# Layer 2's sum over sixteen channels: one strided tensor_reduce on VectorE in place of four halving additions on GpSimd

### What is the reference?

```python
e = stack([tbl_f[ids[:, f]] for f in range(39)], axis=1)     # 512 x 39 x 16
xk = x0 = e
for idx, (W, b) in enumerate(layers):                        # 3 layers, W: 39 x fk x 128
    z = relu(einsum('bhd,bkd,hks->bsd', x0, xk, W) + b)      # 512 x 128 x 16
    if idx != 2:
        xk = z[:, :64, :]
        direct.append(z[:, 64:, :])
    else:
        direct.append(z)                                     # layer 2: all 128
logit = sum(concatenate(direct, axis=1), axis=-1)            # sum over the 16 channels
h = concatenate([logit, dense_ctx], axis=1)
y = relu(relu(h @ W_top1 + b_top1) @ W_top2 + b_top2) @ W_top3
```

### What was edited?

The fold of layer 2 leaves GpSimd's program. VectorE sums the chunk's sixteen channels in one tensor_reduce, which reads direct[1] with the channel innermost (a stride of 32 elements) and writes 32 values to each of 128 partitions of logits. In phase p it stands in layer 1, behind the product of group 2, and sums chunk p-1; the last two chunks are summed behind the last products. ScalarE's wait before it overwrites direct[1] now counts these reductions, and the top network waits for them too. Layers 0 and 1 are still folded on GpSimd.

```diff
--- before.py
+++ after.py
@@ -69,7 +69,7 @@
 
 def tower(nc, A, fields, out):
     fp32, fp32r, i32 = mybir.dt.float32, mybir.dt.float32r, mybir.dt.int32
-    ALU, ACT = mybir.AluOpType, mybir.ActivationFunctionType
+    ALU, ACT, AXIS = mybir.AluOpType, mybir.ActivationFunctionType, mybir.AxisListType
     RELU = ACT.Relu
 
     with ExitStack() as ctx:
@@ -207,7 +207,7 @@
         SPLIT_NO = {x: n for n, x in enumerate(x for x in EACH if x[2] in SPLIT[x[0]])}
         STACK_NO = {x: n for n, x in enumerate(x for x in STEPS if x[0])}
         FOLDED = [(0, 0), (1, 0), (0, 1), (0, 2), (1, 1)]
-        FOLDED += [x for p in range(1, CHUNKS + 1) for x in ((2, p - 1), (0, p + 2), (1, p + 1)) if x[1] in IN]
+        FOLDED += [x for p in range(1, CHUNKS + 1) for x in ((0, p + 2), (1, p + 1)) if x[1] in IN]
         FOLD_NO = {x: n for n, x in enumerate(FOLDED)}
         PART_AT = {(layer, t): n for n, (layer, t) in enumerate((m, t) for m in range(3) for t in split_tiles(m))}
         WHOLE_AT = {(m, t): n for m in range(3) for n, t in enumerate(whole_tiles(m))}
@@ -354,8 +354,8 @@
             def fold(layer, c):
 
                 n = FOLDS * FOLD_NO[layer, c]
-                part = (slice(0, KEEP), slice(KEEP, PART), slice(0, PART))[layer]
-                column = layer // 2
+                part = (slice(0, KEEP), slice(KEEP, PART))[layer]
+                column = 0
                 src, width = direct[column], N // 2
                 own_done()
                 pool.wait_ge(d_ready[layer], c + 1)
@@ -391,7 +391,6 @@
                     own_done()
                     gather(p + 4)
                     landed(p + 4)
-                fold(2, p - 1)
                 if p + 1 in IN:
                     stack_part(1, p + 1)
                 if p + 2 in IN:
@@ -623,6 +622,12 @@
                     product(0, c, g, rot[0:m, tiles[0]:tiles[-1] + 1, :], left[0:m, None, :].to_broadcast([m, len(tiles), N]))
                     lows(LAG)
 
+            def sum_top(c):
+
+                dve.wait_ge(d_ready[2], c + 1)
+                nc.vector.tensor_reduce(logits[:, 1, c * SUB:(c + 1) * SUB], direct[1][:, :].rearrange("p (d b) -> p b d", b=SUB),
+                                        AXIS.X, ALU.add).then_inc(d_free[2], 1)
+
             def fields_layer(layer, c):
                 b, x = c % 2, xk[layer - 1]
                 dve.wait_ge(x_ready[layer - 1], 2 * (c + 1))
@@ -633,6 +638,8 @@
                     tiles = tiles_of(layer, g)
                     product(layer, c, g, bc[b][:, tiles[0]:tiles[-1] + 1, :], x[:, None, :].to_broadcast([PART, len(tiles), N]))
                     lows(LAG)
+                    if layer == 1 and c >= 2 and g == 2:
+                        sum_top(c - 2)
                 n = STACK_NO[layer, c]
                 if n:
                     dve.wait_ge(stack_low, n)
@@ -645,9 +652,11 @@
                 else:
                     layer0(c)
             lows(-2)
+            sum_top(CHUNKS - 2)
             dve.wait_ge(top_high, 1)
             lower = slice(DENSE_AT[2], DENSE_AT[2] + DENSE)
             nc.vector.tensor_tensor(wt1_parts[lower, :, :], wt1_dense[lower, :, :], wt1_parts[lower, :, :], ALU.subtract).then_inc(top_parts, 1)
+            sum_top(CHUNKS - 1)
 
         @block.tensor
         def _(pe):
@@ -732,9 +741,8 @@
             for m in range(H1 // PART):
                 nc.tensor.matmul(h1_banks[m][:, :], wt1_parts[:, m, :], dense_parts[:, :], start=True, stop=False)
             for at, width, last in ((0, BATCH - SUB, False), (BATCH - SUB, SUB, True)):
-                pe.wait_ge(folded, FOLDS * (FOLD_NO[2, CHUNKS - 1 if last else CHUNKS - 2] + 1))
-                if not last:
-                    pe.wait_ge(folded, FOLDS * (FOLD_NO[1, CHUNKS - 2] + 1))
+                pe.wait_ge(d_free[2], CHUNKS if last else CHUNKS - 1)
+                pe.wait_ge(folded, FOLDS * (FOLD_NO[1, CHUNKS - 1 if last else CHUNKS - 2] + 1))
                 for m in range(H1 // PART):
                     for t in range(2):
                         ins = nc.tensor.matmul(h1_banks[m][:, at:at + width], wt1[:, t, m * PART:(m + 1) * PART], logits[:, t, at:at + width],
```

### What did one profiled run look like?

The page is one execution under the profiler, slowest core; times in us unless marked ns, Lnnn a source line. Parts: engine busy times, 40 slices in busy tenths (PEclk is TensorE's granted clock), DMA queues, the critical chain, the costliest instruction groups (busy, mean ns, idle before and its releaser), DMA issues.

```text
span 674.9 us, 6021 instructions
## 1 busy us (share of the span) xinstructions
PE 638.7 (95%) x1878; PEld 350.3 (52%) x1878; DVE 588.5 (87%) x550; ACT 253.3 (38%) x331; POOL 314.3 (47%) x392
## 2 busy tenths in 40 slices
PE   0777899999999999999999999999999999999998
PEld 0334455555555555555555555555555555555554
DVE  0258598999999999999999999999999999999950
ACT  1122324444444344343344443443433434433322
POOL 6775655436455453546364454536364132122320
PEclk9999699999999999999999999999999999999999
DMA  9689826985757759393857568583948476090200
GB/s 199 171 257 347 236 97 200 286 323 140 259 181 217 246 151 311 73 336 85 317 139 251 194 180 282 149 304 68 341 94 289 155 230 221 13 298 1 68 0 2
DMA packets 126751, 130.12 MB, mean 193 GB/s; under 512 B 60734, under 2 KB 68686, under 8 KB 126719
## 3 DMA queue, kind: packets, MB, share of 16 engines
q1 hardware_dynamic: 117743, 128.23, 59.0%
q0 software_dynamic: 5120, 1.32, 2.1%
q10 hardware_dynamic: 3856, 0.18, 0.4%
HBM read 123.31 MB, written 6.39 MB: 192 GB/s over the span
## 4 chain that ended last, share of the span: by engine, by line
PE 86%; POOL 2%; issue 2%; DMA 2%; DVE 1%; ACT 0%; DVEq 0%; ACTq 0%; POOLq 0%
PE z L677 55%; PE z L667 9%; PE z L668 8%; PE z L669 8%; DMA bc<-fields 2%; POOL emb L333 2%; PE z L684 1%; PE z L685 1%; PE z L750 1%; DVE low L585 1%; PE top L740 1%; DVE raw L601 0%; PE tp L740 0%; PE z L740 0%; PE xk L756 0%
## 5 line engine op out<-in xcount | busy, mean ns | idle before, releaser
L677 PE MATMUL z<-whole,w 128*128 128x512 f32 (+2 forms) x928 | 428.8, 595 | 1.7 <-DVE whole L609 1.0
L677 PEld LDWEIGHTS z<-whole,w 128*128 128x128 f32 (+2 forms) x928 | 175.4, 190 | 157.9 <-issue 140.4
L609 DVE TENSOR_TENSOR whole<-bc,xk 128x1024 f32<-128x1024 f32 (+1 forms) x208 | 231.5, 1134 | 21.5 <-PE z L677 11.6
L436 ACT ACTIVATE high<-raw 128x1024 fp32r<-128x1024 f32 (+1 forms) x128 | 135.4, 1059 | 295.4 <-DVE raw L601 239.0
L333 POOL DMA_INDIRECT emb<-in_tables,rows_all x160 | 168.2, 1052 | 57.4 <-issue 52.4
L585 DVE TENSOR_TENSOR low<-raw,high 128x1024 fp32r<-128x1024 f32 (+1 forms) x128 | 161.5, 1262 | 9.1 <-ACT high L436 9.1
L667 PE MATMUL z<-high,w_high 128*128 128x512 f32 (+1 forms) x256 | 143.7, 561 | 6.6 <-DVE low L585 4.6
L601 DVE TENSOR_TENSOR raw<-bc,xk 128x1024 f32<-128x1024 f32 x112 | 136.0, 1214 | 0.0
L351 POOL TENSOR_TENSOR stack<-stack_raw,stack 64x512 fp32r<-64x512 f32 x32 | 43.6, 1362 | 190.1 <-ACT stack L443 184.0
L668 PE MATMUL z<-high,w_low 128*128 128x512 f32 (+1 forms) x256 | 101.7, 397 | 0.0
L669 PE MATMUL z<-low,w_high 128*128 128x512 f32 (+1 forms) x256 | 101.4, 396 | 0.0
(11 more groups left out here) (61 smaller groups left out, 198.9 us busy)
## 6 DMA issues: line engine op xcount, KB each, us to landing
bc<-fields SPq DMA_DIRECT2D x64, 1024.0 KB, 6.8
rot<-fields SPq DMA_DIRECT2D x16, 1280.0 KB
bc<-fields SPq DMA_DIRECT2D x16, 768.0 KB
rot<-fields SPq DMA_DIRECT2D x16, 512.0 KB
fields<-xt SPq DMA_DIRECT2D x64, 80.0 KB
bc<-fields SPq DMA_DIRECT2D x32, 128.0 KB
rep<-fields SPq DMA_DIRECT2D x48, 80.0 KB
emb<-in_tables,rows_all POOLq DMA_INDIRECT x160
```

What stands on the lines that cost most here:

```text
L436: act.activation(high[0:m, k % PART_SLOTS], raw[0:m, k % RAW_SLOTS], ACT.Copy).then_inc(high_ready, 1)
L609: nc.vector.tensor_tensor(whole[0:rows, n % WHOLE_SLOTS, 0:len(tiles)], left, right, ALU.mult).then_inc(whole_ready, 1)
L677: ins = nc.tensor.matmul(z[layer][:, :], w[layer][0:m, WHOLE_AT[layer, t], :], whole[0:m, k % WHOLE_SLOTS, u], start=(t == 0), stop=(layer ...
```

### What were the times without the change?

| what | value |
| --- | --- |
| median of 3 runs | 679.48 us (672.77 to 683.57) |
| span of the profiled execution | 674.9 us |
| PE (TensorE matmul) busy | 638.7 us, 95% |
| DVE (VectorE) busy | 588.5 us, 87% |
| POOL (GpSimd) busy | 314.3 us, 47% |
| ACT (ScalarE) busy | 253.3 us, 38% |
| granted TensorE clock, mean | 0.992 of full speed |

### Did it help?

Run time went up by 0.73%.

The changed kernel takes 683.6 us as the median of 20 runs (677.22 to 693.85), the kernel before 678.57 us (20 runs beside them). The ratio is 1.0073, with a 95% interval of 1.0048 to 1.0099: slower by 0.73%, which is 5.0 us of 678.57. Runs that stand well above the others of their kernel are left out of ratios. The profiled execution of the changed kernel has a span of 680.8 us, that of before 674.9 us.

A forecast was written before the change was run, and what follows sets the result against it. The prediction took TensorE and VectorE, at the same pace, to bound the kernel, so added VectorE time is paid: 679.5 + 8.4 (reductions) - 1.4 (GpSimd relief) = 686.5 us. It predicted 686 us, range 677 to 695.

The forecast's parts named there:

- VectorE and TensorE run at the same pace: Steady part, 300 to 400 us: TensorE busy all the time, VectorE 97.11 us, so time added to VectorE delays TensorE.
- the reduction stands behind VectorE's wait for a free slot: Layer 1: the reduction comes after the 0.77 us wait at 312.11, so the 1.1 us idle per phase cannot pay.
- The estimate of 0.6 us for one reduction: VectorE, each phase: a 128x512 reduction priced like the stack product, stride unpriced; fourteen phases add 8.4 us.
- The relief of 0.1 us a phase from GpSimd: GpSimd loses four additions a phase, which had stretched a low part from 1.22 to 1.60 us; -1.4 us in all.
- the end is unmoved: End of the kernel: layer 2's last sum is ready before the matmuls preceding its use are through; no time added.
- The strongest way to the other side: Rival: TensorE's queue absorbs late weight loads, the reduction fits VectorE's 1.1 us idle; 679 us or slightly under; no separate chance.

### Why the forecast had the right size and the wrong place

The forecast was 686 us, slower by 7, with the whole cost in the steady phases and none at the end. The change measured slower by 5.0 us (ratio 1.0073, 1.0048 to 1.0099). **The main cause is one reduction out of sixteen**: that of chunk 13, in the phase that has no layer 0, the last one with layer 1. There VectorE reaches the reduction before layer 2's output exists, waits 2.05 us for it, and TensorE then stops for 1.83 us; the distance between two outputs of layer 2 grows from 31.92 to 35.05 us. The kernel before with this one reduction alone put on VectorE also has 35.05 us there and runs at 1.0091 of the time (1.0047 to 1.0135). The changed kernel with this one sum given back to GpSimd has 32.23 us and runs at 1.0013 (0.9972 to 1.0053).

- **That VectorE and TensorE run at the same pace, so that work on VectorE can delay TensorE**, was right. With every reduction moved one group later the phase takes 38.30 us where it took 37.36: the 0.95 us that a reduction holds VectorE are paid almost whole.
- **That the reduction stands behind VectorE's wait for a free slot, so that its idle time cannot pay**, is the step that failed first. The product that waited 0.77 us at 312.11 was taken for one of the groups before the insertion. It was group 3: counted from the start of layer 1 the products are 307.58 (group 0), 308.99 (1), 310.12 (2, split) and 312.11 (3). The reduction comes behind group 2, so right ahead of the wait, and takes its place. Of the 0.96 us that it holds VectorE 0.86 were empty, and 0.10 are paid: 12 phases grew by 0.94 us together, in place of the 8.4 us forecast for fourteen.
- **The estimate of 0.6 us for one reduction**, taken from a product of the same 512 columns with the stride left unpriced, was too low. It takes 1.04 us and holds VectorE for 0.96. With the sum over neighbouring elements, all else equal, it takes 0.68 us, so the estimate was near but for the stride of 32 elements. The Trainium skill, in SBUF — State Buffer, Door 1, says that an access that crosses to a new 16-byte line pays a penalty, so that float32 can be strided for free only up to 4 elements; the two durations agree in direction. The missing 0.36 us mattered: at 0.68 us the phase stays at 37.35 us, that of the kernel before.
- **The relief of 0.1 us a phase from GpSimd** did not come. The low part that took 1.60 us beside an addition on GpSimd still takes 1.60 us (at 332.33 in the changed kernel), and from the start of group 3 to this low part VectorE takes 18.18 us in both kernels (312.11 to 330.29, 314.15 to 332.33). The addition beside it was one over 64 partitions, so of layer 0 or 1, and those folds stay. In the kernel before the four additions that are given up ran in this phase from 319.27 to 321.28 us, beside instructions of VectorE that took 1.21 or 1.22 us as elsewhere. The mean of all low parts in layers 1 and 2 between 100 and 620 us went from 1269 to 1258 ns, about 1 us in all, and the growth of 0.10 us in a phase is accounted for without it.
- **That the end is unmoved**, since layer 2's last sum is ready in time, holds for the last 36.9 us (from chunk 14's output: 16.86 and 20.03 us, as before), where it was looked at, but not for the phase before them. The steady phase was carried over to all fourteen. In the phase without layer 0 VectorE reaches group 2 while TensorE still works on the chunk whose output is to be summed. With this reduction alone put four groups later the wait is gone, the distance falls to 32.91 us and the ratio to 1.0019 (0.9983 to 1.0054).
- **The strongest way to the other side**, that TensorE's queue absorbs late work and the reduction fits into VectorE's idle time, had the outcome of the steady phases right and the reason not: the same reduction one group later was not absorbed, and its phase took 0.94 us more.

So two errors met: 7 us forecast for the fourteen phases taken as alike, where 0.9 were measured in twelve, and nothing for the phase without layer 0, where 3.1 were. The sum of the two, 4.1 us, agrees with the timed 5.0 within its interval (3.3 to 6.7 us). The phase right behind chunk 0's output was 0.5 us longer as well, but it varies by 1.5 us between the traces. The size of the forecast was right by this chance and not by its mechanism.

### What carries over to other kernels?

Work put on an engine that is 97% busy can cost almost nothing or nearly all of its length. Here it hung on whether the engine's next wait lay behind the new work: one group's difference in place made it 0.10 or 0.94 us a phase. To find the place, count the instructions of the loop from its start in the timeline, and do not go by the order of the rows shown. Then look at the phases that lack one of the interleaved steps, where an in-order engine reaches a wait for another's result too early; there, move the one instruction later.

### What did the runs show of the hardware?

- A tensor_reduce from 128x512 to 128x32 float32 on VectorE took 1.04 us with its sixteen inputs 32 elements apart and 0.68 us with neighbours. The same 512 columns as a two-input product took 0.68 us.
- Behind a stop of 1.83 us TensorE's granted clock fell to 0.50 in two traces and stayed at 1.00 in a third, with the same stop. In one the low clock began about 1 us after work had resumed at 614.08. The phase took 0.85 us longer with the fall (35.05 against 34.20 us). Behind stops of 1.00 us (the reduction behind group 6) and 1.46 us (the reduction of neighbours), one trace each, it did not fall. The Trainium skill, in TensorE: Matmul & The Clock Gate, What's actually happening, says that the engine is throttled by default and that activity lifts it to the full clock; the rows at 0.50 and 1.00 are its two levels.
- TensorE shows as busy for 100.00 us of 100 both at a spacing of 37.36 us and at 37.46 us, with 301 or 302 matmuls, since ends are modelled. Its busy share did not tell whether it had room; the spacing of one instruction that comes once a phase did.
